# Attention with 16 heads of 64: norming three of four batches between the units of the batch before

## Chip, core and metric

The kernel runs on one core of one Trainium2 chip. The metric is the device time of one execution in microseconds (us). Shown are the median of three runs and one profiled execution. Engines: TensorE (PE; PEld is its weight load), VectorE (DVE), ScalarE (ACT), GpSimd (POOL), SyncE (SP).

## What is computed

A model of four layers, each a cross attention and a feed-forward net, on x of 4 batches x 512 tokens x 256, with a context of 512 x 192 per batch. Everything is float32. The sublayer that changes is the attention of the second layer, and what it needs of the routed net before it:

```python
x = x + _L0_ffn_ref(_layernorm(x), ...)        # each token: two of eight experts, weighted
x = x + _L1_xattn_ref(_layernorm(x), ctx_768, Wq, Wk, Wv, Wo, bo)
# _layernorm: (x - mean) / sqrt(var + 1e-5) over the 256 columns
# _L1_xattn_ref: 16 heads of 64
#   q, k, v = x @ Wq, context @ Wk, context @ Wv
#   out = softmax(q k^T / 8) v, heads joined;  out @ Wo + bo
```

## The kernel before

The experts of the net before write one row per token and expert into `sorted_y` in HBM. `wide_head_attention` begins with a call of `layer_norm` (line 506) with `results`: GpSimd gathers, by indirect DMA, the two rows of each token (16 tiles of 128 tokens, two gathers each, 32 in all, line 267), and VectorE adds them, weighted, to `k.x` (line 201), batch by batch. Then it takes the statistics of the rows (line 206), and after the last batch the aggregates (line 210), ScalarE's square root (line 257), a reciprocal with one Newton step (lines 217 to 221), and the normed rows (line 236; two tiles by GpSimd, line 273). TensorE turns these, and VectorE and ScalarE copy the turned rows into `k.xT` (line 193). SyncE loads the weights meanwhile (`load_weights`).

A new block follows, with its own order written out for each engine. GpSimd scales `wq` (line 548), clears `k_lo`, and adds the bias `bo` to all 16 tiles of `k.x` (line 551). Then all engines go through units: a unit is one head and one tile of 128 queries, 64 units to a batch, 256 in all. `SLOTS` numbers the steps of the loop; in slot i TensorE turns the probabilities of unit i - 5, makes the scores of unit i, mixes values with the probabilities of earlier units, and does what `extras(i)` lists: the projections of q, k and v for the next packet of two heads, in slots 1, 3 and 5 of each eight (I call the place in the eight units 0 to 7), and output projections, four of them every 32 slots, from slot 44 on. VectorE, in its slot, takes the maximum of unit i's scores (line 745), the inverse sum of unit i - 2 (line 750), the low parts of projections (lines 717, 725, 729) and of turned probabilities (line 740). ScalarE does the exponents (line 688) and the high parts. GpSimd multiplies the probabilities with the inverse (line 555). There are two banks for scores; four banks form a ring (`ring_bank`, `ring_free`) for turned probabilities and projections, in the order of the dictionary `at`.

Of the kernel before, what the change touches and what calls it, by code (L numbers as in the profile page):

```python
# [19 lines left out]
I32 = mybir.dt.int32  # L20
# [118 lines left out]

def layer_norm(nc, k, eps, eps_again=None, rows=None, rows_too=False, add_norm=False, results=None, early=None):  # L140

# [6 lines left out]
    with ExitStack() as ctx:  # L148
        sb, sem, pool_sem = tensors(nc, ctx, k)
        stats, moments = sb("ln_stats", [P, TILES, 6]), sb("ln_moments", [P, TILES, 2])  # L150
        v, s, r, w, rstd = (sb("ln_" + n, [P, TILES]) for n in ("var", "std", "inv", "work", "rstd"))
        v2, rboth = sb("ln_var_again", [P, TILES]), sb("ln_rstd_both", [P, TILES])
        result = rows if rows is not None else sb("ln_result", [P, TILES, D])
        once = result if eps_again is None else sb("ln_once", [P, TILES, D]) if add_norm else None
        turn = rows is None or rows_too
# [4 lines left out]
        if results is not None:  # L160
            sorted_y, places, weights = results
            y = sb("results_of_tokens", [P, TILES, 2, D])
            gathered = [pool_sem(f"gathered{b}") for b in range(BATCH)]
        block = ctx.enter_context(nc.Block())
        rounds = 1 if eps_again is None else 2
        factors = rstd if rounds == 1 else rboth
        BY_POOL = [] if add_norm else [6, 12]
        BY_DVE = [t for t in range(TILES) if t not in BY_POOL]
        ADD_BY_POOL = 11
# [10 lines left out]
        def _(dve):  # L180
# [13 lines left out]

            for b in range(BATCH):
                tiles = range(BT * b, BT * (b + 1))
                if results is not None:
                    dve.wait_ge(gathered[b], 16 * 2 * BT)
                    for n in range(2):
                        for t in tiles:  # L200
                            dve.scalar_tensor_tensor(k.x[:, t, :], y[:, t, n, :], weights[:, t, n:n + 1], k.x[:, t, :],
                                                     ALU.mult, ALU.add).then_inc(chain, 1)
                        done += BT
                        dve.wait_ge(chain, done)
                for t in tiles:
                    dve.bn_stats(stats[:, t, :], k.x[:, t, :]).then_inc(chain, 1)
                done += BT
            dve.wait_ge(chain, done)
            for t in range(TILES):
                dve.bn_aggr(moments[:, t, :], stats[:, t, :]).then_inc(chain, 1)  # L210
            done += TILES
            dve.wait_ge(chain, done)
# [25 lines left out]
            if add_norm:  # L238
                for t in range(TILES):
                    dve.tensor_scalar(once[:, t, :], k.x[:, t, :], moments[:, t, 0:1], rstd[:, t:t + 1],  # L240
                                      ALU.subtract, ALU.mult).then_inc(once_done, 1)
                for t in range(ADD_BY_POOL, TILES):
                    dve.wait_ge(once_done, t + 1)
                    dve.tensor_tensor(k.x[:, t, :], k.x[:, t, :], once[:, t, :], ALU.add)
            for b in range(BATCH if turn else 0):
                keep(b)

        @block.scalar
        def _(act):
            def keep(b):  # L250
                for c in range(0, DC, 2):
                    act.wait_ge(turned, DC * b + c + 1)
                    act.activation(batch_columns(b, c), k.ps[:, DC * b + c, :], ACT.Copy).then_inc(copied_act, 1)

            for n, var in enumerate((v, v2)[:rounds]):
                act.wait_ge(var_ready, n + 1)
                act.activation(s[:], var[:], ACT.Sqrt).then_inc(std_ready, 1)
            for b in range(BATCH if turn else 0):
                keep(b)

        if BY_POOL or add_norm or results is not None:
            @block.gpsimd
            def _(pool):
                if results is not None:
                    for t in range(TILES):
                        for n in range(2):
                            pool.indirect_dma_start(out=y[:, t, n, :], out_offset=None, in_=sorted_y,
                                                    in_offset=bass.IndirectOffsetOnAxis(ap=places[:, t, n:n + 1], axis=0))\
                                .then_inc(gathered[t // BT], 16)
                if BY_POOL:  # L270
                    pool.wait_ge(factors_ready, 1)
                for t in BY_POOL:
                    pool.tensor_scalar(result[:, t, :], k.x[:, t, :], moments[:, t, 0:1], factors[:, t:t + 1],
                                       ALU.subtract, ALU.mult).then_inc(normed_pool, 1)
                for t in range(ADD_BY_POOL if add_norm else 0):
                    pool.wait_ge(once_done, t + 1)
                    pool.tensor_tensor(k.x[:, t, :], k.x[:, t, :], once[:, t, :], ALU.add)

        if turn:
            @block.tensor  # L280
            def _(pe):
                for b in range(BATCH):
                    for c in range(DC):
# [163 lines left out]
def wide_head_attention(nc, k, wq, wk, wv, wo, bo, results):  # L447
# [14 lines left out]


    OUT_AT = GROUP * P_UNITS + MIX_LAG + 2

    def extras(i):
        found = []
        if i == -1:
            found += [("q", 0), ("k", 0)]
        if i == 0:  # L470
            found += [("v", 0)]
        n, r = divmod(i, P_UNITS)
        if i >= 0 and r in (1, 3, 5) and n + 1 < PACKETS:
            found.append(("qkv"[r // 2], n + 1))
        n, r = divmod(i - OUT_AT, GROUP * P_UNITS)
        if n >= 0 and r in range(0, 2 * BT, 2) and n < PACKETS // GROUP:
            found.append(("out", BT * n + r // 2))
        return found
# [12 lines left out]
    with ExitStack() as ctx:  # L491
        sb, sem, _ = tensors(nc, ctx, k)
        wq_sb, wk_sb, wv_sb = (sb("wq", [P, DC, heads * head_dim]), sb("wk", [CP, CC, heads * head_dim]),
# [11 lines left out]

        layer_norm(nc, k, 1e-5, results=results, early=load_weights)
        q_both, k_hi, k_lo = (sb(n, [P, 2 * QK_SETS, SEQ], F32R) for n in ("q_both", "k_hi", "k_lo"))
# [11 lines left out]
        turned, turn_hi, ring_free = sem("turned"), sem("turn_hi"), sem("ring_free")  # L519
        mixed, shifted, merged, out_done = sem("mixed"), sem("shifted"), sem("merged"), sem("out_done")  # L520
        block = ctx.enter_context(nc.Block())

# [23 lines left out]
        def _(pool):  # L546
            pool.wait_ge(loaded, ALL_LOADED)
            pool.tensor_scalar(wq_sb[:], wq_sb[:], scale, 1.0, ALU.mult, ALU.mult).then_inc(scaled_q, 1)
            pool.memset(k_lo[:].bitcast(F32), 0.0).then_inc(zeroed, 1)
            for t in range(TILES):  # L550
                op = pool.tensor_tensor(k.x[:, t, :], k.x[:, t, :], bo_sb[:], ALU.add)
            op.then_inc(biased, 1)
            for u in range(UNITS):
                wait_apart(pool, inverted, u + 1, passed)
                pool.tensor_scalar(probs[:, u % PROBS, :], probs[:, u % PROBS, :], inv[:, u % 8:u % 8 + 1], 1.0,  # L555
                                   ALU.mult, ALU.mult).then_inc(normed, 1)

        @block.tensor
        def _(pe):
# [9 lines left out]
            def project_qk(kind, n):  # L569
                b, m = n // CHUNKS, n % CHUNKS  # L570
                bank, cols, tokens = ring_bank((kind, n)), slice(m * P, (m + 1) * P), slice(b * SEQ, (b + 1) * SEQ)
                if kind == "q":
                    pairs = [(wq_sb[:, c, cols], k.xT[:, c, tokens]) for c in range(DC)]
# [15 lines left out]
            def project_out(n):  # L589
# [8 lines left out]
                mm.then_inc(out_done, 1)  # L598

            def project(item):  # L600
                kind, n = item
                if kind == "v":
                    project_v(n)
# [107 lines left out]
        def _(dve):  # L711
            def take(item):
# [7 lines left out]
                elif kind == "k":  # L720
# [3 lines left out]
                    for (hi, r), (lo, _) in zip(halves(k_hi, n), halves(k_lo, n)):  # L724
                        op = dve.tensor_tensor(lo[r, :], k.ps[r, bank_of(item), :], hi[r, :].bitcast(F32), ALU.subtract)
                    op.then_inc(ring_free, 1)
                elif kind == "v":
                    dve.wait_ge(v_hi, n + 1)
                    dve.tensor_tensor(v_part(n, 1), v_in_bank(n), v_part(n, 0).bitcast(F32), ALU.subtract).then_inc(ring_free, 1)
                else:  # L730
                    dve.wait_ge(out_done, n + 1)
                    if n == 0:
                        dve.wait_ge(biased, 1)
                    t = BT * (n // (BT * CHUNKS // GROUP)) + n % BT
# [17 lines left out]
            def add_parts(h):  # L752
# [4 lines left out]
                dve.tensor_tensor(part, k.ps[here, O_BANKS[h % 2], :], part, ALU.add).then_inc(merged, 1)  # L757

            for i in SLOTS:
                j = i - MIX_LAG - 1  # L760
                if 0 <= j < UNITS and (j + 1) % BT == 0:
# [2082 lines left out]
```

## Time and profile before

| | us |
|---|---|
| median of 3 runs | 3265.92 (3261.57 to 3266.76) |
| the profiled execution | 3272.51 |
| its span in the trace | 3271.1 |
| busy: TensorE, VectorE | 2692.8 (82%), 2337.6 (71%) |
| busy: ScalarE, GpSimd | 1862.0 (57%), 1293.1 (40%) |

Shares are means over the whole model; the changed stage lies between 534 and about 1205 us of the span. A busy TensorE there is not TensorE at its peak: the ends of matmuls are modelled.

### The profile page before, as it was taken

To read this page: it belongs to the slowest core of one execution; us is meant where nothing else is said; L and a number is where in the kernel's file an instruction comes from. 1 tells how busy PE (TensorE), PEld (TensorE's weight loads), DVE (VectorE), ACT (ScalarE), POOL (GpSimd) and SP (SyncE) were. 2 spreads that over 40 slices of the span, in tenths; PEclk is the share of its full clock that TensorE was granted. 3 is DMA by queue.
4 is the path that set the end of the run, shared out by engine and by line. 5 is a ranking of instruction groups with operands and counts; after the bars stand their busy time and mean duration, and the time that the engine had idled before them with its cause. 6 is when DMAs were issued, how large, how long until landed. Compare 5 with 4: busy or idle time off the path is not lost. (4 is left out here: it accounts for less than half of the span.)

```text
span 3271.1 us, 52411 instructions
## 1 busy us (share of the span) xinstructions
PE 2692.8 (82%) x17556; PEld 2303.1 (70%) x17564; DVE 2337.6 (71%) x4943; ACT 1862.0 (57%) x3899; POOL 1293.1 (40%) x1164
## 2 busy tenths in 40 slices
PE   7748994699999984799569999999437966999936
PEld 4438994587877873799548888888416955888823
DVE  5435664688888874466568888888585655999978
ACT  1116772477777751577347777777133425899923
POOL 0056886332222225688642222222104735444500
PEclk9959997899999995899879999999658988999968
DMA  4016664000000011676410000000015534333010
GB/s 129 26 53 221 220 222 144 18 14 14 17 14 16 15 33 42 202 225 225 140 30 15 15 15 15 15 15 15 26 34 156 126 66 84 72 78 69 10 41 24
DMA packets 174151, 238.10 MB, mean 73 GB/s; under 512 B 27248, under 2 KB 135016, under 8 KB 173952
## 3 DMA queue, kind: packets, MB, share of 16 engines
q1 hardware_dynamic: 149152, 198.23, 20.9%
q0 software_dynamic: 12288, 25.31, 3.2%
q10 hardware_dynamic: 12512, 12.06, 1.1%
q8 instruction: 107, 1.75, 0.2%
q14 instruction: 92, 0.75, 0.1%
HBM read 172.68 MB, written 45.56 MB: 67 GB/s over the span
## 5 line engine op out<-in xcount | busy, mean ns | idle before, releaser
L555 POOL TENSOR_SCALAR probs<-probs,inv 128x512 f32<-128x512 f32 x256 | 177.2, 692 | 415.5 <-DVE inv L750 415.5
L2385 ACT ACTIVATE banks<-banks,bias 128x256 f32<-128x256 f32 (+1 forms) x432 | 191.8, 477 | 254.2 <-PE banks L2307 254.1
L2460 DVE CAST a_hi<-banks 128x512 fp32r<-128x512 f32 x248 | 171.0, 690 | 228.8 <-ACT banks L2385 227.6
L949 POOL TENSOR_SCALAR probs<-probs,inv 128x1088 f32<-128x1088 f32 x128 | 150.1, 1173 | 461.5 <-DVE inv L1243 461.5
L1427 POOL TENSOR_SCALAR probs<-probs,inv 128x512 f32<-128x512 f32 x256 | 177.3, 693 | 202.4 <-DVE inv L1651 202.4
L745 DVE TENSOR_REDUCE neg_max<-banks 128x1 f32<-128x512 f32 x256 | 175.7, 686 | 97.2 <-PE banks L618 96.6
L1222 DVE TENSOR_TENSOR probsT_lo<-banks,probsT_hi 128x512 fp32r<-128x512 f32 (+1 forms) x320 | 201.4, 634 | 16.1 <-ACT probsT_hi L1142 8.8
L1646 DVE TENSOR_REDUCE neg_max<-banks 128x1 f32<-128x512 f32 x256 | 175.9, 688 | 20.1 <-PE banks L1487 17.3
L1563 ACT ACTIVATE probs<-banks,neg_max 128x512 f32<-128x512 f32 x256 | 178.1, 696 | 19.1 <-DVE neg_max L1646 18.6
L688 ACT ACTIVATE probs<-banks,neg_max 128x512 f32<-128x512 f32 x256 | 176.2, 689 | 22.0 <-DVE neg_max L745 20.1
L1142 ACT ACTIVATE probsT_hi<-banks 128x512 fp32r<-128x512 f32 (+1 forms) x320 | 169.3, 554 | 17.5 <-PE banks L1069 13.6
L2462 DVE TENSOR_TENSOR a_lo<-banks,a_hi 128x512 fp32r<-128x512 f32 x248 | 171.5, 692 | 8.5
L1069 PE MATMUL banks<-ident,probs 128*128 128x128 f32 x1152 | 168.2, 273 | 10.4 <-POOL probs L949 10.4
L740 DVE TENSOR_TENSOR probsT_lo<-banks,probsT_hi 128x512 fp32r<-128x512 f32 x256 | 174.2, 681 | 2.6 <-ACT probsT_hi L680 0.5
L1641 DVE TENSOR_TENSOR probsT_lo<-banks,probsT_hi 128x512 fp32r<-128x512 f32 x256 | 173.6, 678 | 0.7 <-ACT probsT_hi L1555 0.7
L1069 PEld LDWEIGHTS banks<-ident,probs 128*128 128x128 f32 x1152 | 137.4, 141 | 47.8 <-issue 15.6
L1555 ACT ACTIVATE probsT_hi<-banks 128x512 fp32r<-128x512 f32 x256 | 154.3, 603 | 28.5 <-PE banks L1494 28.5
L680 ACT ACTIVATE probsT_hi<-banks 128x512 fp32r<-128x512 f32 x256 | 151.9, 594 | 21.5 <-PE banks L624 21.5
L2250 POOL TENSOR_TENSOR w_lo<-xT,w_hi 128x1024 fp32r<-128x1024 f32 x52 | 124.8, 2400 | 90.3 <-ACT w_hi L2349 90.3
L1226 DVE TENSOR_REDUCE main_max<-banks 128x1 f32<-128x1024 f32 x128 | 155.5, 1215 | 4.2 <-PE banks L1058 4.1
L1494 PE MATMUL banks<-ident,probs 128*128 128x128 f32 x1024 | 154.5, 273 | 0.7 <-DVEq L1604 0.4
L624 PE MATMUL banks<-ident,probs 128*128 128x128 f32 x1024 | 153.7, 272 | 0.0
(418 smaller groups left out, 9740.1 us busy)
## 6 DMA issues: line engine op xcount, KB each, us to landing
first_raw<-in_L_ffn_W SPq DMA_DIRECT2D x32, 1024.0 KB, 6.4
xT<-in_L_ffn_W SPq DMA_DIRECT2D x30, 1024.0 KB, 6.2
first_raw<-in_L_ffn_fc_w SPq DMA_DIRECT2D x24, 1024.0 KB, 7.2
xT<-in_L_ffn_fc_w SPq DMA_DIRECT2D x22, 1024.0 KB, 6.2
rows<-sorted_x SPq DMA_DIRECT2D x46, 256.0 KB, 2.7
sorted_y<-y ACTq DMA_DIRECT2D x46, 256.0 KB, 3.1
k_hi<-k_hi SPq DMA_DIRECT2D x64, 128.0 KB, 2.3
k_hi<-k_hi SPq DMA_DIRECT2D x32, 256.0 KB, 3.4
```

The source lines that it names most:

```text
L555: pool.tensor_scalar(probs[:, u % PROBS, :], probs[:, u % PROBS, :], inv[:, u % 8:u % 8 + 1], 1.0, ALU.mult, ALU.mult).then_inc(normed, 1)
L688: act.activation(probs[:, u % PROBS, :], k.ps[:, u % S_SETS, :], ACT.Exp, bias=neg_max[:, u % 8:u % 8 + 1], accum_out=den[:, u % 8:u % 8 + ...
L740: dve.tensor_tensor(pT_lo[to], k.ps[:, bank_of(("turn", u)), :].rearrange("p (t q) -> p t q", q=P), pT_hi[to].bitcast(F32), ALU.subtract). ...
L745: dve.tensor_reduce(neg_max[:, u % 8:u % 8 + 1], k.ps[:, u % S_SETS, :], AX.X, ALU.max, negate=True).then_inc(maxed, 1)
L1069: mm = pe.transpose(k.ps[:, bank_of(item), cols], probs[:, v % PROBS, t * P:(t + 1) * P], k.ident[:])
L1222: dve.tensor_tensor(pT_lo[to], src, pT_hi[to].bitcast(F32), ALU.subtract).then_inc(ring_free, 1)
L1427: pool.tensor_scalar(probs[:, u % PROBS, :], probs[:, u % PROBS, :], inv[:, u % 8:u % 8 + 1], 1.0, ALU.mult, ALU.mult).then_inc(normed, 1)
L1563: act.activation(probs[:, u % PROBS, :], k.ps[:, u % S_SETS, :], ACT.Exp, bias=neg_max[:, u % 8:u % 8 + 1], accum_out=den[:, u % 8:u % 8 + ...
L1641: dve.tensor_tensor(pT_lo[to], k.ps[:, bank_of(("turn", u)), :].rearrange("p (t q) -> p t q", q=P), pT_hi[to].bitcast(F32), ALU.subtract). ...
L1646: dve.tensor_reduce(neg_max[:, u % 8:u % 8 + 1], k.ps[:, u % S_SETS, :], AX.X, ALU.max, negate=True).then_inc(maxed, 1)
L2385: op = act.activation(up_of, up_of, act_fn, bias=bias[:, u, f:f + 1])
L2462: dve.tensor_tensor(a_lo[g % RING][:, :EACH * B], up_of, a_hi[g % RING][:, :EACH * B].bitcast(F32), ALU.subtract).then_inc(split_done, 1)
```

## The change

`layer_norm` gets the number of batches that it norms; the attention calls it with one. The gathers, additions, norm, turning and bias of batches 1 to 3 go into the attention's block. GpSimd issues their 24 gathers after its normalizations of units 2 to 9 (batch 1), and every second unit from 12 to 42 (batches 2 and 3), and adds the bias to each batch's four tiles late. VectorE does one step of `prepare` at the head of each slot, from slot 20 of the batch before: eight additions, four statistics, aggregates and a first guess of the inverse root from the bits of the variance, three slots with a Newton step each, and four normed tiles. The first guess is half the variance's bits taken from a constant, in integers. TensorE turns them in slots 41 and 43 as new items "x" of the ring, and VectorE copies them into `k.xT` one slot later. Batch 0 keeps ScalarE's root in `layer_norm`.

```diff
-def layer_norm(nc, k, eps, ..., results=None, early=None):
+def layer_norm(nc, k, eps, ..., results=None, early=None, batches=BATCH):
+    tiles_n = batches * BT
...
-        BY_POOL = [] if add_norm else [6, 12]
-        BY_DVE = [t for t in range(TILES) if t not in BY_POOL]
+        BY_POOL = [] if add_norm or batches < BATCH else [6, 12]
+        BY_DVE = [t for t in range(tiles_n) if t not in BY_POOL]
...
 (wide_head_attention)
+    PREP_AT = 20
+    STATS_AT, AGGR_AT, NORM_AT, TURN_X_AT, BIAS_AT = 8, 12, 16, 21, 27
+    MAGIC_ROOT = 1597463007.0
+    def prep(i):
+        b, r = divmod(i - PREP_AT, heads * BT)
+        return (b + 1, r) if 0 <= b < BATCH - 1 else (0, -1)
...
+        b, r = prep(i)
+        if r in (TURN_X_AT, TURN_X_AT + 2):
+            found.append(("x", DC * b + (r - TURN_X_AT) // 2))
...
-        layer_norm(nc, k, 1e-5, results=results, early=load_weights)
+        layer_norm(nc, k, 1e-5, results=results, early=load_weights, batches=1)
...
 (GpSimd)
-            for t in range(TILES):
-                op = pool.tensor_tensor(k.x[:, t, :], k.x[:, t, :], bo_sb[:], ALU.add)
-            op.then_inc(biased, 1)
+            gather_at = [*range(2, 2 + 2 * BT), *range(12, 12 + 8 * BT, 2)]
+            for t in range(BT):
+                add_bias(t)
             for u in range(UNITS):
                 wait_apart(pool, inverted, u + 1, passed)
                 pool.tensor_scalar(probs[...], probs[...], inv[...], 1.0, ALU.mult, ALU.mult).then_inc(normed, 1)
+                if u in gather_at:
+                    gather(2 * BT + gather_at.index(u))
+                b, r = prep(u)
+                if r in range(BIAS_AT, BIAS_AT + BT):
+                    if r == BIAS_AT:
+                        wait_apart(pool, x_normed, BT * b, passed)
+                    add_bias(BT * b + r - BIAS_AT)
 (TensorE)
+            def turn_x(n):
+                b, c, bank = n // DC, n % DC, ring_bank(("x", n))
+                pe.wait_ge(x_normed, BT * b)
+                for t in range(BT):
+                    mm = pe.transpose(k.ps[:, bank, t * P:(t + 1) * P], normal[:, t, c * P:(c + 1) * P], k.ident[:])
+                mm.then_inc(x_turned, 1)
 (VectorE)
+                elif kind == "x":
+                    b, c = divmod(n, DC)
+                    dve.wait_ge(x_turned, n - DC + 1)
+                    dve.tensor_copy(k.xT[:, c, b * SEQ:(b + 1) * SEQ], k.ps[:, bank_of(item), :]).then_inc(ring_free, 1)
...
+            def step(op):       # counts, and waits for the operation
...
+            def prepare(b, r):
+                t = BT * b + r % BT
+                if r in range(0, 2 * BT):
+                    n = r // BT
+                    if r == 0:
+                        dve.wait_ge(gathered[b], 16 * 2 * BT)
+                    if n:
+                        dve.wait_ge(added, 2 * BT * (b - 1) + r % BT + 1)
+                    dve.scalar_tensor_tensor(k.x[:, t, :], y[:, t - BT, n, :], weights[:, t, n:n + 1], k.x[:, t, :],
+                                             ALU.mult, ALU.add).then_inc(added, 1)
+                elif r in range(STATS_AT, STATS_AT + BT):
+                    dve.wait_ge(added, 2 * BT * (b - 1) + BT + r % BT + 1)
+                    dve.bn_stats(stats[:, r % BT, :], k.x[:, t, :]).then_inc(added_stats, 1)
+                elif r == AGGR_AT:
+                    dve.wait_ge(added_stats, BT * b)
+                    for m in range(BT):
+                        op = dve.bn_aggr(moments[:, m, :], stats[:, m, :])
+                    step(op)
+                    step(dve.tensor_scalar(var[:], moments[:, :, 1], 1e-5, None, ALU.add))
+                    step(dve.tensor_scalar(rstd[:].bitcast(I32), var[:].bitcast(I32), 1, None, ALU.logical_shift_right))
+                    step(dve.tensor_scalar(rstd[:].bitcast(I32), rstd[:].bitcast(I32), -1.0, MAGIC_ROOT, ALU.mult, ALU.add))
+                elif r in range(AGGR_AT + 1, AGGR_AT + 4):
+                    step(dve.tensor_tensor(rwork[:], rstd[:], rstd[:], ALU.mult))
+                    step(dve.tensor_tensor(rwork[:], rwork[:], var[:], ALU.mult))
+                    step(dve.tensor_scalar(rwork[:], rwork[:], -0.5, 1.5, ALU.mult, ALU.add))
+                    step(dve.tensor_tensor(rstd[:], rstd[:], rwork[:], ALU.mult))
+                elif r in range(NORM_AT, NORM_AT + BT):
+                    m = r - NORM_AT
+                    dve.tensor_scalar(normal[:, m, :], k.x[:, BT * b + m, :], moments[:, m, 0:1], rstd[:, m:m + 1],
+                                      ALU.subtract, ALU.mult).then_inc(x_normed, 1)
             for i in SLOTS:
+                b, r = prep(i)
+                if r >= 0:
+                    prepare(b, r)
```

## Rows read from the trace of the kernel before

**Rows 1.** Two stretches: length; busy of PE, PEld, DVE, ACT, POOL; clock; DMA.
```profile
650.00:702.00 52.00, 50.35 (x313) 40.78 (x312) 45.69 (x94) 41.35 (x94) 16.62 (x24) 1.00 0.07 16
702.00:720.00 18.00, 18.00 (x112) 15.64 (x111) 13.28 (x29) 11.61 (x27) 4.18 (x7) 1.00 0.07 16
```

**Rows 2.** Timeline of GpSimd, 534 to 592 us: start, duration, what, idle before.
```profile
534.14 0.99 POOL L267 DMA_INDIRECT results_of_tokens<-sorted_y,places  x1 [15.43 <-POOLq L2134]
...
573.30 0.95 POOL L267 DMA_INDIRECT results_of_tokens<-sorted_y,places  x1 [0.30 <-issue]
...
591.72 1.90 POOL L548 TENSOR_SCALAR wq<-wq 128x2048 f32<-128x2048 f32 x1 [5.11 <-POOLq L148]
```

**Rows 3.** Timeline of VectorE, 549 to 592 us.
```profile
549.57 3.42 DVE L201 SCALAR_TENSOR_TENSOR x<-results_of_tokens,weights,x 128x256 f32<-128x256 f32 x8 [18.85 <-DMA results_of_tokens<-sorted_y,places]
553.02 1.41 DVE L206 BATCH_NORM_STATS2 ln_stats<-x 128x6 f32<-128x256 f32 x4
...
580.96 1.17 DVE L210 BATCH_NORM_AGGREGATE ln_moments<-ln_stats 128x2 f32<-128x6 f32 x16
...
582.97 0.18 DVE L218 TENSOR_TENSOR ln_work<-ln_var,ln_inv 128x16 f32<-128x16 f32 x1
583.18 0.17 DVE L219 TENSOR_TENSOR ln_work<-ln_work,ln_inv 128x16 f32<-128x16 f32 x1
...
583.94 5.07 DVE L236 TENSOR_SCALAR ln_result<-x,ln_moments,ln_rstd 128x256 f32<-128x256 f32 x14 [0.16 <-DVE ln_rstd L221]
588.93 2.46 DVE L193 COPY xT<-banks 128x512 f32<-128x512 f32 x4
```

**Rows 4.** Timeline of SyncE's queue, 500 to 630 us.
```profile
536.68 5.75 SPq L504 DMA_DIRECT2D bo<-in_L_xattn_bo  x1
```

**Rows 5.** DMA issues from 530 to 620 us, the last number: us to landing.
```profile
bo<-in_L_xattn_bo SPq DMA_DIRECT2D x1, 128.0 KB, 16.1
```

**Rows 6.** Waits from 649.8 to 705.1 us: us in total, times, longest.
```profile
DVE neg_max L745 <- PE banks L618: 6.8, 11, 0.7
```

**Rows 7.** Timeline of VectorE, 649.8 to 668 us, maxima of units 4, 6, 1, 2, 4.
```profile
649.87 0.69 DVE L745 TENSOR_REDUCE neg_max<-banks 128x1 f32<-128x512 f32 x1 [0.74 <-PE banks L618]
...
654.95 0.69 DVE L745 TENSOR_REDUCE neg_max<-banks 128x1 f32<-128x512 f32 x1 [0.47 <-PE banks L618]
...
659.43 0.68 DVE L745 TENSOR_REDUCE neg_max<-banks 128x1 f32<-128x512 f32 x1
...
662.22 0.69 DVE L745 TENSOR_REDUCE neg_max<-banks 128x1 f32<-128x512 f32 x1 [0.72 <-PE banks L618]
...
667.23 0.69 DVE L745 TENSOR_REDUCE neg_max<-banks 128x1 f32<-128x512 f32 x1 [0.72 <-PE banks L618]
```

**Rows 8.** Timelines of ScalarE, TensorE and GpSimd, 657 to 660 us.
```profile
657.53 0.69 ACT L688 ACTIVATE probs<-banks,neg_max 128x512 f32<-128x512 f32 x1 [0.58 <-DVE neg_max L745]
658.12 0.19 ACT L688 ACTIVATION_READ_ACCUMULATOR probs<-banks,neg_max 128x1 f32 x1
...
657.98 0.60 PE L624 MATMUL banks<-ident,probs 128*128 128x128 f32 x4
658.36 0.50 PE L617 MATMUL banks<-k_hi,q_both 128*128 128x512 f32 x1
...
659.02 0.69 POOL L555 TENSOR_SCALAR probs<-probs,inv 128x512 f32<-128x512 f32 x1 [0.56 <-DVE inv L750]
```

**Rows 9.** Single lines, whole span: duration ns min/median/max, first and last start.
```profile
L240 DVE TENSOR_SCALAR ln_once<-x,ln_moments,ln_rstd x16: 401/948/959, 1228.0 to 1238.9; 128x256 f32<-128x256 f32 x16
...
L277 POOL TENSOR_TENSOR x<-x,ln_once x11: 904/907/965, 1228.5 to 1237.2; 128x256 f32<-128x256 f32 x11
...
L551 POOL TENSOR_TENSOR x<-x,bo x16: 713/718/727, 595.3 to 605.6; 128x256 f32<-128x256 f32 x16
...
L555 POOL TENSOR_SCALAR probs<-probs,inv x256: 691/692/700, 612.5 to 1198.3; 128x512 f32<-128x512 f32 x128
...
  DVE inv L750: 415.5, 255
```

More of the change, by code:

```diff
@@ L136, in _, with layer_norm @@
                                     k.ps[:CP, CC * b + c, :]).then_inc(copied, 1)
-def layer_norm(nc, k, eps, eps_again=None, rows=None, rows_too=False, add_norm=False, results=None, early=None):
+def layer_norm(nc, k, eps, eps_again=None, rows=None, rows_too=False, add_norm=False, results=None, early=None, batches=BATCH):
+    tiles_n = batches * BT
     with ExitStack() as ctx:
         sb, sem, pool_sem = tensors(nc, ctx, k)
[L150 to L154, printed above, removed]
+        stats, moments = sb("ln_stats", [P, tiles_n, 6]), sb("ln_moments", [P, tiles_n, 2])
+        v, s, r, w, rstd = (sb("ln_" + n, [P, tiles_n]) for n in ("var", "std", "inv", "work", "rstd"))
+        v2, rboth = sb("ln_var_again", [P, tiles_n]), sb("ln_rstd_both", [P, tiles_n])
+        result = rows if rows is not None else sb("ln_result", [P, tiles_n, D])
+        once = result if eps_again is None else sb("ln_once", [P, tiles_n, D]) if add_norm else None
         turn = rows is None or rows_too
@@ L161, in layer_norm @@
             sorted_y, places, weights = results
-            y = sb("results_of_tokens", [P, TILES, 2, D])
-            gathered = [pool_sem(f"gathered{b}") for b in range(BATCH)]
+            y = sb("results_of_tokens", [P, tiles_n, 2, D])
+            gathered = [pool_sem(f"gathered{b}") for b in range(batches)]
         block = ctx.enter_context(nc.Block())
@@ L193, in keep @@
                     dve.tensor_copy(batch_columns(b, c), k.ps[:, DC * b + c, :]).then_inc(copied_dve, 1)
-            for b in range(BATCH):
+            for b in range(batches):
                 tiles = range(BT * b, BT * (b + 1))
@@ L208, in _ @@
             dve.wait_ge(chain, done)
-            for t in range(TILES):
+            for t in range(tiles_n):
                 dve.bn_aggr(moments[:, t, :], stats[:, t, :]).then_inc(chain, 1)
-            done += TILES
+            done += tiles_n
             dve.wait_ge(chain, done)
@@ L238, in _ @@
             if add_norm:
-                for t in range(TILES):
+                for t in range(tiles_n):
                     dve.tensor_scalar(once[:, t, :], k.x[:, t, :], moments[:, t, 0:1], rstd[:, t:t + 1],
                                       ALU.subtract, ALU.mult).then_inc(once_done, 1)
-                for t in range(ADD_BY_POOL, TILES):
+                for t in range(ADD_BY_POOL, tiles_n):
                     dve.wait_ge(once_done, t + 1)
                     dve.tensor_tensor(k.x[:, t, :], k.x[:, t, :], once[:, t, :], ALU.add)
-            for b in range(BATCH if turn else 0):
+            for b in range(batches if turn else 0):
                 keep(b)
@@ L257, in _ @@
                 act.activation(s[:], var[:], ACT.Sqrt).then_inc(std_ready, 1)
-            for b in range(BATCH if turn else 0):
+            for b in range(batches if turn else 0):
                 keep(b)
@@ L264, in _ @@
                 if results is not None:
-                    for t in range(TILES):
+                    for t in range(tiles_n):
                         for n in range(2):
@@ L281, in _ @@
             def _(pe):
-                for b in range(BATCH):
+                for b in range(batches):
                     for c in range(DC):
@@ L491, in wide_head_attention @@
     with ExitStack() as ctx:
-        sb, sem, _ = tensors(nc, ctx, k)
+        sb, sem, pool_sem = tensors(nc, ctx, k)
         wq_sb, wk_sb, wv_sb = (sb("wq", [P, DC, heads * head_dim]), sb("wk", [CP, CC, heads * head_dim]),
@@ L504, in load_weights @@
             sp.dma_start(bo_sb[:], bo.rearrange("(a n) -> a n", a=1).to_broadcast([P, D])).then_inc(loaded, 16)
-        layer_norm(nc, k, 1e-5, results=results, early=load_weights)
+        layer_norm(nc, k, 1e-5, results=results, early=load_weights, batches=1)
+        sorted_y, places, weights = results
+        y = sb("results_of_tokens", [P, TILES - BT, 2, D])
+        normal = sb("normal_rows", [P, BT, D])
+        stats, moments = sb("stats", [P, BT, 6]), sb("moments", [P, BT, 2])
+        var, rwork, rstd = (sb("prep_" + n, [P, BT]) for n in ("var", "work", "rstd"))
         q_both, k_hi, k_lo = (sb(n, [P, 2 * QK_SETS, SEQ], F32R) for n in ("q_both", "k_hi", "k_lo"))
@@ L520, in wide_head_attention @@
         mixed, shifted, merged, out_done = sem("mixed"), sem("shifted"), sem("merged"), sem("out_done")
+        gathered = [pool_sem(f"gathered{b}") for b in range(BATCH)]
+        added, counted = sem("results_added"), sem("prep_steps")
+        x_normed, x_turned, added_stats = sem("x_normed"), sem("x_turned"), sem("prep_stats")
         block = ctx.enter_context(nc.Block())
@@ L549, in _, with add_bias, gather @@
             pool.memset(k_lo[:].bitcast(F32), 0.0).then_inc(zeroed, 1)
-            for t in range(TILES):
-                op = pool.tensor_tensor(k.x[:, t, :], k.x[:, t, :], bo_sb[:], ALU.add)
-            op.then_inc(biased, 1)
+            def add_bias(t):
+                pool.tensor_tensor(k.x[:, t, :], k.x[:, t, :], bo_sb[:], ALU.add).then_inc(biased, 1)
+            def gather(j):
+                t, n = divmod(j, 2)
+                pool.indirect_dma_start(out=y[:, t - BT, n, :], out_offset=None, in_=sorted_y,
+                                        in_offset=bass.IndirectOffsetOnAxis(ap=places[:, t, n:n + 1], axis=0))\
+                    .then_inc(gathered[t // BT], 16)
+            gather_at = [*range(2, 2 + 2 * BT), *range(12, 12 + 8 * BT, 2)]
+            for t in range(BT):
+                add_bias(t)
             for u in range(UNITS):
@@ L571, in project_qk @@
                 bank, cols, tokens = ring_bank((kind, n)), slice(m * P, (m + 1) * P), slice(b * SEQ, (b + 1) * SEQ)
+                if n % CHUNKS == 0 and b and kind == "q":
+                    pe.wait_ge(ring_free, taken(("x", DC * b + DC - 1)))
                 if kind == "q":
@@ L598, in project_out @@
                 mm.then_inc(out_done, 1)
+            def turn_x(n):
[4 more added lines that the diff above has]
+                mm.then_inc(x_turned, 1)
             def project(item):
                 kind, n = item
-                if kind == "v":
+                if kind == "x":
+                    turn_x(n)
+                elif kind == "v":
                     project_v(n)
@@ L731, in take @@
                     dve.wait_ge(out_done, n + 1)
-                    if n == 0:
-                        dve.wait_ge(biased, 1)
+                    if n % BT == 0:
+                        dve.wait_ge(biased, BT * (n // (BT * CHUNKS // GROUP) + 1))
                     t = BT * (n // (BT * CHUNKS // GROUP)) + n % BT
@@ L757, in add_parts @@
                 dve.tensor_tensor(part, k.ps[here, O_BANKS[h % 2], :], part, ALU.add).then_inc(merged, 1)
+            steps = 0
+            def step(op):
+                nonlocal steps
+                op.then_inc(counted, 1)
+                steps += 1
+                dve.wait_ge(counted, steps)
+            def prepare(b, r):
[28 more added lines that the diff above has]
+                                      ALU.subtract, ALU.mult).then_inc(x_normed, 1)
```

## Prediction

> **What bounds the kernel now.** I read four views, in this order: the table of stretches, the timeline from the end of the stage before to the first unit, the waits of the unit loop, and its timeline by engine. In the table of stretches [rows 1] the reader is to see two kinds of loop time. Where no output projection runs (650 to 702 us), TensorE is busy 50.35 us of 52.00 and VectorE 45.69; where one runs (702 to 720 us), TensorE fills all 18.00 us and VectorE only 13.28. So TensorE sets the pace of the loop, and VectorE is close behind it except around the output projections.
>
> Ahead of the loop stands a stretch in which TensorE has nothing. GpSimd issues 32 gathers from 534.14 to 574.25 us, one every 1.25 us [rows 2]. VectorE starts on batch 0 at 549.57 us, when that batch's eight gathers have landed, and must then wait for each later batch; its last aggregates begin at 580.96, the normed rows at 583.94, the last copy to xT ends at 591.39 [rows 3], and GpSimd's scaling of wq, the first work of the attention block, begins at 591.72 [rows 2]. The whole chain is on the path: nothing of the attention can start before it.
>
> **What the change takes from that stretch.** Batch 0 keeps its eight gathers, so its first addition stays at 549.57 (the gathers ahead of it in the queue are the same; what followed them could at most have slowed it). From there: eight additions 3.42, four statistics 1.41, to 554.43 [rows 3]. Four aggregates instead of sixteen, 4 x 1.17/16 = 0.29, to 554.72. From the end of the aggregates to the first normed tile took 1.81 us (582.13 to 583.94), and ScalarE's root stays in it: 556.53. Four normed tiles at 5.07/14 = 0.36 each, 1.45, to 557.98. From the last normed tile of VectorE (589.01) to the scaling of wq took 2.71 us; that holds transposes, one or more copies and the block's end, and I keep it whole: 560.7. The weights that GpSimd also waits for are not later: the last of them, bo, was issued from 536.68 to 542.43 and landed 16.1 us after issue [rows 4, 5], 558.5 at the latest. So the start comes 591.7 - 560.7 = 31.0 us sooner. Twelve of the 16 bias additions leave this place too, but these ended well before the first normalization by GpSimd was due, so I count nothing for them. The 24 gathers move onto GpSimd between its normalizations: 0.95 + 0.30 us each beside 0.69, 1.94 in a unit that has one. GpSimd idles 415.5 us in this loop [rows 9]; a result is needed by TensorE three slots after the inverse, so the delay of one gather is covered. Were it not, each of the 24 would cost up to 1.25 us, 30 us in all. Twelve late bias additions of 0.72 [rows 9] are covered likewise, an output projection wanting them only 60 units later.
>
> **What the change puts into the loop.** Per batch, VectorE gets, in slots 20 to 44 of the batch before: eight additions 3.42, four statistics 1.41, four aggregates and three more small steps 0.29 + 3 x 0.21, twelve Newton steps at 0.21 (582.97 to 583.18 is one) 2.52, four normed tiles 1.45, two copies of 2.46/4 each 1.23 [rows 3]. Sum 10.95 us. The first steps on integer bits have no row; I take the 0.21 of the other small steps.
>
> What covers it? In these slots (649.8 to 705.1 us for batch 1; the pattern recurs) VectorE waits 6.8 us in all, for TensorE's scores [rows 6]. The output projections, where it has more room, begin only at slot 44. So at least 10.95 - 6.8 = 4.15 us per batch cannot be hidden. Whether all 6.8 can be used depends on where they lie. Each period of eight units has three waits, 0.72, 0.72 and 0.47 us, ahead of its units 2, 4 and 6, because TensorE then projects q, k and v; from the maximum of unit 6 to that of unit 1 VectorE has none (654.95 to 659.43) [rows 7]. Lateness that arises elsewhere is carried into the next wait. It stops TensorE at unit 7: there ScalarE's exponent has waited 0.58 us for VectorE's maximum and starts at once behind it (657.53), and TensorE's scores two units later (658.36) follow as that exponent's read ends, at 658.31 [rows 8].
>
> I book this slot by slot, adding each step, taking off a wait at units 2, 4 and 6 and paying what is left at unit 7. Slots 20 to 23 (0.43 each): the first falls into its wait, the others leave 0.8. Slots 24 to 31 (four additions, four statistics): 3.1 less 1.94 leaves 1.2, and 0.5 more for the shared port (below), 1.7. Slots 32 to 39: aggregates 0.9, Newton steps 3 x 0.84, four tiles 1.45 and 0.5 for the port make 5.4, less 1.94 leaves 3.5. Together 6.0 us per batch. The copies of slots 42 and 44 follow TensorE's own transposes, and VectorE's waits there grow by as much; I count them as covered, else 1.23. The transposes are new TensorE work inside a full loop: two groups of four at 0.38 (657.98 to 658.36) [rows 8], 0.8. Sum 6.8 us per batch, 20.4 for three.
>
> **A port that VectorE and GpSimd share.** In another stage, 16 instructions by which VectorE norms 128x256 from SBUF to SBUF took 948 ns in the middle and 401 at least, while GpSimd added tiles beside it at 907 instead of 718 ns [rows 9]. In the loop today GpSimd's normalization takes 691 to 700 ns throughout: VectorE's operations there read PSUM, and nothing collides. The additions, the products of the Newton steps and the normed tiles are of the colliding kind. GpSimd's instruction runs for 0.69 of each 2.17 us (eight units in 17.36, from 649.87 to 667.23 [rows 7]), and begins just behind the inverse, so that a step that opens a bare slot (units 0 and 1) meets its end by some 0.28 us (659.02 + 0.69 against 659.43 [rows 7, 8]); that is the 0.5 per period above. The Trainium skill (SBUF — State Buffer, section "SBUF: two separate sides") speaks against the change here: a VectorE operation with two SBUF inputs and a GpSimd operation that reads SBUF take the port pair in turns, each for a whole instruction. By that rule the sum would be that of the third rival below if they always met, and 1.0 us per batch less if never; the 948 ns agree with it. VectorE's additions ran no slower beside gathers, 3.42 for eight, so the gathers themselves are not priced.
>
> **The sum.** The profiled execution took 3272.51 us, of which 3271.1 are its span; 3272.51 - 31.0 + 20.4 = 3261.9. It lies 6.6 us above the median of the runs shown. By the median, 3265.92 - 31.0 + 20.4 = 3255.3, which I give as 3255.
>
> **The rivals.** First, all waits are used and lateness runs on into the output projections: 4.15 x 3 = 12.5, so 3247. For it: the waits are regular, and scores, exponents and transposes are buffered. Against it: the wait ahead of slot 20 is too early for any backlog, and the Newton steps come all in a row.
>
> Second, nothing is covered: TensorE is delayed by every step, because only two score banks lie between the engines. 10.95 + 0.8 = 11.75, for three 35.3, so 3270. For it: ScalarE and TensorE stand tight at unit 7. Against: the exponents of units 1, 3 and 5 wait for the copies of q, k and v anyway.
>
> Third, and slower: the shared port. If each of the eight additions, four tiles and four groups of small steps meets a GpSimd instruction, each pays between 0.345 (the other stage's 11.28/16 = 0.705 per tile against 0.36) and 0.69; at 0.52 that is 8.3 in place of the 1.0 in the 6.8, 14.1 in all, times three 42.3, so 3277. It decides from 31.0/3 = 10.3 us per batch onward. For it: the 948 ns. Against: GpSimd is busy in under a third of the loop.
>
> Fourth, the start shrinks by less: batch 0's chain could meet a colder TensorE or a later block end. Each microsecond there counts once; 5 us would give 3260.
>
> **How the numbers follow.** Forecast 0.45 (its own range 3249 to 3262), all covered 0.22, nothing covered 0.14, the port 0.11, a weaker start 0.08. A measurement here cannot tell less than about 0.2% (6.5 us) from no change, so faster means under 3259.4 and slower over 3272.5. The forecast is faster for 0.36 of its 0.45, the first rival wholly, the fourth for half: 0.62. Same gets 0.09 of the forecast, 0.09 of the second, 0.03 of the fourth: 0.21. Slower is the port, 0.05 of the second and 0.01 of the fourth: 0.17. The range is 3243 to 3276: 4 us under the full cover, since batch 0's rows may also land a little sooner, and up to the port's lower price.
>
> **What would show it.** Scaling of wq begins near 560.7 us after eight gathers; else the first term is wrong. The 24 slots from slot 20 on take about 58 us instead of today's 52.1 (three periods of 17.36), and VectorE waits for scores for under 2 us of it instead of 6.8. Additions and normed tiles stay near 0.48 and 0.40 us each; if they read 0.7 to 1.2, the port decides. GpSimd's results keep arriving before TensorE asks; a wait of TensorE for them in slots 2 to 9 would prove the gathers too long. The prediction is wrong if a batch's slots stretch by over 10 us, or by under 4.

## The result and the profile after

The changed kernel takes 3254.99 us (median of 6 runs, 3252.41 to 3256.91) against 3267.05 us before (6 runs): ratio 0.9964, 95% interval 0.9952 to 0.9976, so 8 to 16 us faster. The forecast was 3255, with a range of 3243 to 3276.

The profiled span fell by 20.1 us, from 3271.1 to 3251.0, but that is more than the change did. I cut both traces at the first gather and at the first statistics of the next norm: the stage takes 668.2 us (530.86 to 1199.10) instead of 677.9 (534.14 to 1212.01), 9.6 less. The other 10.5 us lie before and behind it, where the two programs do the same work; from the last maximum to the end of the span, the nine profiled executions of this study lie between 2068.5 and 2075.7 us in no order. I therefore compare kernels by the stage.

The start answers to [rows 2, 3]. GpSimd after (start, duration, what, idle before):

```profile
530.86 0.99 POOL L269 DMA_INDIRECT results_of_tokens<-sorted_y,places  x1 [15.41 <-POOLq L2235]
...
539.66 0.95 POOL L269 DMA_INDIRECT results_of_tokens<-sorted_y,places  x1 [0.30 <-issue]
557.09 1.90 POOL L572 TENSOR_SCALAR wq<-wq 128x2048 f32<-128x2048 f32 x1 [16.49 <-POOLq L150]
```

And VectorE after:

```profile
546.35 3.38 DVE L203 SCALAR_TENSOR_TENSOR x<-results_of_tokens,weights,x 128x256 f32<-128x256 f32 x8 [18.89 <-DMA results_of_tokens<-sorted_y,places]
549.76 1.41 DVE L208 BATCH_NORM_STATS2 ln_stats<-x 128x6 f32<-128x256 f32 x4
551.20 0.38 DVE L212 BATCH_NORM_AGGREGATE ln_moments<-ln_stats 128x2 f32<-128x6 f32 x4
...
553.26 1.39 DVE L238 TENSOR_SCALAR ln_result<-x,ln_moments,ln_rstd 128x256 f32<-128x256 f32 x4 [0.16 <-DVE ln_rstd L223]
556.07 0.69 DVE L195 COPY xT<-banks 128x512 f32<-128x512 f32 x1 [1.42 <-PE banks L290]
```

From the first gather to the scaling of `wq` are 26.23 us instead of 57.58, 31.35 less (booked: 31.0). From there to the first maximum of the loop it takes 1.0 us more than before, 13.92 for 12.92. The reader sees why in TensorE's first projection, four matmuls in 3.75 us, where they took 2.97 before (first before, then after):

```profile
593.76 2.97 PE L577 MATMUL banks<-xT,wq 128*128 128x512 f32 x4 [3.79 <-POOL wq L548]
```
```profile
553.73 2.30 PE L290 MATMUL banks<-ident,ln_result 128*128 128x128 f32 x8 [27.06 <-DVE ln_result L238]
559.14 3.75 PE L622 MATMUL banks<-xT,wq 128*128 128x512 f32 x4 [3.11 <-POOL wq L572]
```

and in the granted clock (last column but two) of the 4 us at the end of the turning and of the 4 us behind them, first before, then after:

```profile
588.00:592.00 4.00, 1.97 (x19) 1.73 (x16) 3.40 (x8) 1.53 (x3) 0.28 (x1) 1.00 0.00 0
592.00:596.00 4.00, 2.24 (x4) 1.16 (x5) 0.00 (x0) 0.00 (x0) 4.00 (x3) 0.82 0.00 2
```
```profile
553.00:557.00 4.00, 2.30 (x8) 1.48 (x8) 2.17 (x6) 0.60 (x1) 0.00 (x0) 0.50 0.00 2
557.00:561.00 4.00, 1.86 (x3) 0.86 (x4) 0.00 (x0) 0.00 (x0) 3.91 (x3) 0.50 0.01 2
```

After the change TensorE turns 8 blocks ahead of the pause instead of 32, and stays at the lower of its levels (0.50 of 2.4 GHz, 1.2). The price is not fixed, though. The seven kernels of the experiments below start in the same way, and their first projection, too, takes 3.46 to 3.75 us; yet the way from the scaling of `wq` to the first maximum takes them from 12.48 us (557.03 to 569.51, without the norm) to 14.58 us (557.82 to 572.40, gathers first), against 12.92 in the one trace of before. So the 1.0 us is what this trace paid; over all eight it lies between 0.4 us less than before and 1.7 us more.

The loop is best measured from the start of the first maximum to that of the last. Single line of that maximum, before and after (duration ns min/median/max, first and last start us):

```profile
L745 DVE TENSOR_REDUCE neg_max<-banks x256: 672/684/693, 604.6 to 1195.4; 128x1 f32<-128x512 f32 x128
```
```profile
L803 DVE TENSOR_REDUCE neg_max<-banks x256: 662/682/693, 571.0 to 1182.5; 128x1 f32<-128x512 f32 x128
```

To two decimals 590.73 us before and 611.45 after: 20.7 us longer (booked: 20.4). So -31.35 + 1.0 + 20.7 = -9.6 us, the stage's own difference. Where the 20.7 lie is seen in two stretches after (length; busy of TensorE, its loads, VectorE, ScalarE, GpSimd; clock; DMA), the 24 slots with VectorE's steps for batch 1, and 24 slots of the same kind without:

```profile
616.20:675.10 58.90, 52.95 (x322) 41.75 (x321) 55.86 (x129) 42.92 (x95) 29.11 (x36) 1.00 0.16 41
698.50:750.50 52.00, 50.34 (x314) 40.72 (x313) 45.76 (x94) 41.44 (x94) 17.34 (x25) 1.00 0.07 16
```

The second is that of [rows 1] again. In the first VectorE is busy for 55.86 us of 58.90, 10.1 us more than in the second, while the length grows by 6.8, from the 52.1 of the same slots before; slots 44 to 51 take another 0.25 us. The waits of the first stretch answer to [rows 6] (us in total, times, longest):

```profile
ACT probs L742 <- DVE neg_max L803: 9.9, 14, 1.0
...
PE banks L671 <- ACT probs L742: 5.3, 10, 0.8
...
PEld banks L678 <- POOL probs L591: 1.2, 2, 1.0
DVE neg_max L803 <- PE banks L672: 1.2, 1, 1.2
```

Of the 6.8 us in [rows 6], 5.8 stand ahead of the maxima of these 24 slots, the rest ahead of the next two; 1.2 are left after. Before, from 649.8 to 705.1 us, the first two waits of the list above were short:

```profile
ACT probs L688 <- DVE neg_max L745: 1.7, 3, 0.6
PE banks L617 <- ACT probs L688: 1.6, 6, 0.3
```

Now ScalarE waits 9.9 us for VectorE, and TensorE 5.3 for ScalarE: VectorE sets the pace. The third line of the list was not expected: TensorE waits for GpSimd's probabilities. In the whole loop it does so six times, 3.6 us. GpSimd has itself been waiting, for VectorE's inverse, which stands behind the inserted steps in VectorE's queue. The gathers are not the reason: the last of them begins at 676.9 us, and four of the six waits come later, from 785 us on.

Single lines after, weighted additions, normed tiles, first product of a Newton step, GpSimd's multiplication, to be held against [rows 9]:

```profile
L833 DVE SCALAR_TENSOR_TENSOR x<-results_of_tokens,weights,x x24: 464/644/879, 615.4 to 948.5; 128x256 f32<-128x256 f32 x24
```
```profile
L854 DVE TENSOR_SCALAR normal_rows<-x,moments,prep_rstd x12: 393/469/534, 655.6 to 978.0; 128x256 f32<-128x256 f32 x12
```
```profile
L848 DVE TENSOR_TENSOR prep_work<-prep_rstd x9: 151/395/399, 646.5 to 968.4; 128x4 f32<-128x4 f32 x9
```
```profile
L591 POOL TENSOR_SCALAR probs<-probs,inv x256: 687/692/925, 578.9 to 1185.4; 128x512 f32<-128x512 f32 x128
```

The port shows: a product of 128x4 takes 0.16 us alone, and 0.40 when GpSimd is at work. One such pair, GpSimd's multiplication and VectorE's product, from their timelines:

```profile
646.22 0.69 POOL L591 TENSOR_SCALAR probs<-probs,inv 128x512 f32<-128x512 f32 x1 [1.59 <-DVE inv L808]
```
```profile
646.53 0.40 DVE L848 TENSOR_TENSOR prep_work<-prep_rstd 128x4 f32<-128x4 f32 x1
```

The product begins inside the multiplication and ends 0.02 us behind it. GpSimd's longest multiplication is now 925 ns, where 700 was the limit.

### The profile page after: what moved, and what is told of

Read it like the earlier page. It is cut to its first block and busy times, and to the rows that moved or that the text cites. A ratio compares the mean times of both kernels' runs of the same rounds, so it can differ in the third digit from the quotient of the medians.

```text
span 3251.0 us, 52485 instructions
## 1 busy us (share of the span) xinstructions
PE 2690.5 (83%) x17556; PEld 2295.1 (71%) x17564; DVE 2350.0 (72%) x4993; ACT 1863.2 (57%) x3896; POOL 1293.0 (40%) x1162
## 5 line engine op out<-in xcount | busy, mean ns | idle before, releaser
L1243 ACT ACTIVATE probsT_hi<-banks 128x512 fp32r<-128x512 f32 (+1 forms) x320 | 169.4, 554 | 17.5 <-PE banks L1170 13.6
L1170 PE MATMUL banks<-ident,probs 128*128 128x128 f32 x1152 | 168.2, 273 | 10.5 <-POOL probs L1050 10.5
```

Source lines behind the costliest of these rows:

```text
L1170: mm = pe.transpose(k.ps[:, bank_of(item), cols], probs[:, v % PROBS, t * P:(t + 1) * P], k.ident[:])
```

## The experiments

All loops below are first maximum to last maximum, as above; the times in the fences are rounded to 0.1 us, those in the text are not.

**Is it VectorE's and TensorE's work at all, or the gathers?** This one leaves the additions and the norm of batches 1 to 3 out, with the turning and the copies, so that their attention reads what stood in `xT`; gathers and late biases stay.

```diff
-        if r in (TURN_X_AT, TURN_X_AT + 2):
-            found.append(("x", DC * b + (r - TURN_X_AT) // 2))
...
-                if r >= 0:
-                    prepare(b, r)
+                if r == 0:
+                    dve.wait_ge(gathered[b], 16 * 2 * BT)
```

> Leaves out the additions, statistics, norm, turning and copies of batches 1 to 3 (their attention then reads what stood in xT); gathers and late bias additions stay. The loop, from the start of the first maximum to that of the last, took 590.7 us before and 611.5 us after the change. If all of the 20.7 us comes from VectorE's steps and TensorE's transposes, the loop is back at 590.7 within 0.5 us. If GpSimd's gathers, late bias additions or the gathers' traffic hold units up, it stays 2 us or more above that.

```profile
L797 DVE TENSOR_REDUCE neg_max<-banks x256: 673/682/694, 569.5 to 1159.6; 128x1 f32<-128x512 f32 x128
```

590.10 us: the loop is that of before. The 24 gathers, spread over units, and the late biases cost nothing.

**Is it the port?** The step stands behind the maximum of its slot, not ahead of it; GpSimd has then finished.

```diff
-                b, r = prep(i)          # ahead of add_parts and maximum
-                if r >= 0:
-                    prepare(b, r)
...
                     maximum(i)
+                b, r = prep(i)
+                if r >= 0:
+                    prepare(b, r)
                 if 0 <= i - 2 < UNITS:
                     invert(i - 2)
```

> Each step of the norm stands behind the slot's maximum instead of ahead of it, so that it meets no multiplication of GpSimd, which follows the inverse. Theory of the shared port as a small term: the weighted additions read about 0.47 us throughout instead of 0.64 in the middle, which gives back 24 x 0.15 + 6 x 0.25 + 12 x 0.06, about 6 us of VectorE's time, and the loop is 3 to 7 us shorter than 611.5, as the maximum itself is not held up either. Rival, that only the sum of work against VectorE's waits counts: 611.5 less than 2 us. Rival, that a later inverse makes TensorE wait for GpSimd: longer than 611.5.

```profile
L803 DVE TENSOR_REDUCE neg_max<-banks x256: 668/681/693, 571.6 to 1178.4; 128x1 f32<-128x512 f32 x128
```
```profile
L833 DVE SCALAR_TENSOR_TENSOR x<-results_of_tokens,weights,x x24: 467/471/485, 617.4 to 945.7; 128x256 f32<-128x256 f32 x24
```

606.77 us, 4.7 less. The additions now take 467 to 485 ns throughout: the collisions are gone, and the loop is shorter by 1.6 us per batch. Summed over the 24 additions, 12 tiles and 9 first products, VectorE's busy time falls by 5.8 us (23.3 to 17.5), of which the loop gives back 4.7. The maximum also comes sooner here, which isn't separated from it, so the port's share is at most those 4.7. The whole kernel took 3251.05 us in its one run.

**Is it the sum of the work, or where it stands?** First the same steps 12 slots later, so that the Newton steps and normed tiles meet the output projections:

```diff
-    PREP_AT = 20
+    PREP_AT = 32
```

> The same steps begin at slot 32 instead of 20, so that the Newton steps and normed tiles fall into slots 45 to 51, where output projections leave VectorE 6.3 us of waits. Theory of cover: some 5 us per batch more is covered, the loop is 10 to 15 us shorter than 611.5 (596 to 601). Theory that each step costs its length wherever it stands: within 2 us of 611.5.

```profile
L803 DVE TENSOR_REDUCE neg_max<-banks x256: 662/681/693, 571.6 to 1171.8; 128x1 f32<-128x512 f32 x128
```

600.21 us, 11.2 less than 611.45, with the same instructions. The time of a step depends on its slot. Then the steps only in slots that begin with a wait of VectorE, and the rest beside the output projections:

```diff
-    PREP_AT = 20
+    STEPS_AT = {14: [0], 18: [1], 20: [2], 22: [3], 26: [4], 28: [5], 30: [6], 34: [7],
+                36: [8], 38: [9], 42: [10], 44: [11], 45: [12], 46: [13], 47: [14], 49: [15],
+                50: [16, 17], 51: [18, 19], 53: [21], 55: [23], 56: [27], 57: [28], 58: [29], 59: [30]}
     def prep(i):
-        b, r = divmod(i - PREP_AT, heads * BT)
-        return (b + 1, r) if 0 <= b < BATCH - 1 else (0, -1)
+        b, at_slot = divmod(i, heads * BT)
+        return (b + 1, STEPS_AT.get(at_slot, [])) if 0 <= b < BATCH - 1 else (0, [])
...
```

> The same steps, one in each slot ahead of which VectorE waits (units 2, 4 and 6 of eight: slots 14, 18, 20, 22, 26, 28, 30, 34, 36, 38, 42, 44), and aggregates, Newton steps and normed tiles in slots 45 to 51 beside the output projections; transposes in slots 53 and 55. Theory of cover: only TensorE's transposes (0.8 us per batch) and a remainder of about 1 us per batch are left: loop 593 to 598 us, total 13 to 18 us below the changed kernel's 3255. Theory that each step costs its length: 611.5 again. Theory that the port decides: between, 602 to 608, as collisions do not go away.

Maximum, the stretch of 24 slots that answers to the first above, and the additions:

```profile
L807 DVE TENSOR_REDUCE neg_max<-banks x256: 669/681/694, 569.7 to 1164.1; 128x1 f32<-128x512 f32 x128
```
```profile
614.80:667.00 52.20, 50.53 (x314) 40.81 (x314) 49.91 (x103) 41.63 (x94) 29.52 (x36) 1.00 0.18 46
```
```profile
L837 DVE SCALAR_TENSOR_TENSOR x<-results_of_tokens,weights,x x24: 472/660/675, 601.4 to 946.6; 128x256 f32<-128x256 f32 x24
```

594.48 us, 17.0 less. The kernel takes 3239.97 us (5 runs, 3238.96 to 3240.90), ratio to before 0.9913 (0.9899 to 0.9926): it beats the kernel before and the changed one. The reader should see two things. The 24 slots have their 52 us of before again although VectorE does 4.1 us more in them, and ScalarE waits 1.7 us for VectorE's maxima there, as before. And the additions still collide with GpSimd, at 660 ns in the middle: there the collision falls into a wait and costs nothing. What decides is cover; the port only makes uncovered steps longer. TensorE's waits for GpSimd are gone as well, here and with the steps 12 slots later: they came from where VectorE's steps stood.

**What is left of it?** As the last, without the turning and the copies, so that `xT` keeps what stood there.

```diff
-        for r in found_steps:
-            if r in (TURN_X_AT, TURN_X_AT + 2):
-                found.append(("x", DC * b + (r - TURN_X_AT) // 2))
...
```

> As the version with the steps in VectorE's waits (loop 594.5 us), but leaves out TensorE's turning of batches 1 to 3 and the copies to xT (their attention then reads what stood there). If the 1.3 us per batch that this version still costs are the transposes and their copies, the loop is at 590.1 to 591.0, that of before; if they are a late step of VectorE, it stays at 594.

```profile
L802 DVE TENSOR_REDUCE neg_max<-banks x256: 669/682/693, 573.5 to 1164.3; 128x1 f32<-128x512 f32 x128
```

590.76 us, before's loop to 0.03 us. So turning and copying cost 3.7 us for three batches, 1.24 each, and every other step can be hidden. In the version with them, TensorE takes 0.43 and 0.44 us from the start of a group of four transposes to its next instruction (694.10 to 694.53, 697.29 to 697.73), 0.87 of the 1.24. The other 0.4 us were not separated; behind the first copy a maximum comes late, and ScalarE waits 1.2 us for it, which points to the copies.

**What do the change's other two parts bring?** The 24 gathers ahead of the first unit instead of between units:

```diff
+            for j in range(2 * BT, 2 * TILES):
+                gather(j)
             for u in range(UNITS):
...
-                if u in gather_at:
-                    gather(2 * BT + gather_at.index(u))
```

> The 24 gathers of batches 1 to 3 are issued in a row ahead of GpSimd's first normalization instead of between units. At 1.25 us each they end 30 us after the bias, some 14.6 us after the first normalization was due. If spreading them is what keeps them off the path, the loop is 10 to 15 us longer than the changed kernel's 611.5. If the later units make the lag good, it is longer by under 3 us.

```profile
L803 DVE TENSOR_REDUCE neg_max<-banks x256: 661/683/694, 572.4 to 1196.6; 128x1 f32<-128x512 f32 x128
```
```profile
PE banks L678 <- POOL probs L593: 11.6, 1, 11.6
```

(The second fence: a wait between 570 and 630 us.) 624.18 us, 12.7 more than 611.45: TensorE waits once, 11.6 us, for the first normalized probabilities. Spreading is worth that.

And ScalarE's root for batches 1 to 3:

```diff
-                    step(...)   # guess from the bits, and three Newton steps
+                    dve.tensor_scalar(var[:], moments[:, :, 1], 1e-5, None, ALU.add).then_inc(var_ready, 1)
+                elif r == AGGR_AT + 2:
+                    dve.wait_ge(std_ready, b)   # then a reciprocal and four small steps
...
+                if r == AGGR_AT + 1:            # ScalarE, at the end of its slot
+                    act.wait_ge(var_ready, b)
+                    act.activation(std[:], var[:], ACT.Sqrt).then_inc(std_ready, 1)
```

> The inverse root of batches 1 to 3 by ScalarE's square root, a reciprocal and one Newton step instead of VectorE's guess from the bits and three steps. VectorE loses 14 small steps and gains 5 and a wait, some 1.9 us per batch in uncovered slots; ScalarE gets a root of 0.2 us and two table loads of 1.28 us each, per batch, in a slot whose exponent is not far from the path. If both are uncovered, the loop is 0 to 4 us longer than 611.5. If ScalarE's loads are covered by its waits, 4 to 6 us shorter.

```profile
L809 DVE TENSOR_REDUCE neg_max<-banks x256: 664/683/694, 571.1 to 1190.2; 128x1 f32<-128x512 f32 x128
```
```profile
646.86 1.28 ACT L768 ACT_TABLE_LOAD   x1
648.16 0.20 ACT L768 ACTIVATE prep_std<-prep_var 128x4 f32<-128x4 f32 x1
648.38 0.59 ACT L753 ACTIVATE oT<-banks 64x512 f32<-64x512 f32 x1
649.00 1.20 ACT L721 ACTIVATE q_both<-banks 64x512 fp32r<-64x512 f32 x2
650.21 1.28 ACT L744 ACT_TABLE_LOAD   x1
```

(The second fence: ScalarE's timeline in the first such slot.) 619.07 us, 7.6 more, outside both of the ranges expected. Both table loads lie between two exponents, 2.56 us; each batch's slots 28 to 35 grow by 1.7 to 2.9 us against the changed kernel. VectorE's smaller work earned nothing back that could be seen. The trace shows VectorE waiting there instead, first for the root and later, after TensorE has waited 2.9 us for an exponent, for scores:

```profile
648.39 0.18 DVE L852 RECIPROCAL prep_inv<-prep_std 128x4 f32<-128x4 f32 x1 [0.82 <-ACT prep_std L768]
...
657.90 0.69 DVE L809 TENSOR_REDUCE neg_max<-banks 128x1 f32<-128x512 f32 x1 [2.70 <-PE banks L674]
```

No run separates the two loads from the wait for the root.

## Why the prediction came out as it did

**The start** was booked at -31.0 and came at -31.35: the chain of batch 0 follows the rows step by step, with a sixteen-tile chain cut to four. The fourth rival, a colder TensorE, is seen in the first projection. In this trace it took 1.0 us back, so -30.35 in all; as that figure changes from trace to trace, from -0.4 to 1.7, no run shows it as a price of the change.

**VectorE's uncovered steps** were booked at 6.0 us per batch, waits and port included. Slots 20 to 40 grew by 5.6 us (44.30 to 49.92). The mechanism is shown from both sides: without the steps the loop is before's, and with the steps in the waits and beside the output projections only turning and copying remain. The size was in part luck: without the port 5.0 were booked, and where the collisions are gone, behind the maximum, these slots grew by 4.2 to 4.4 (to 48.47 to 48.71). By that run, this part was booked too high and the port too low. (A period's waits, booked at 1.94 us, add up to 1.91 by [rows 7], which moves no term.) The first rival (all waits used, 12.5 us for three batches) and the second (nothing covered, 35.3) are both refused by 20.7 in the changed kernel.

**The port** was booked at 1.0 us per batch inside those 6.0; taking the collisions away gave up to 1.6 back. It was undersized because I counted two bare places per period and 0.28 us each: additions of 0.65 to 0.88 us for 0.47 stand ahead of units 2, 4 and 6 as well. So one sign of the prediction failed: additions and normed tiles, which were to stay near 0.48 and 0.40 us, read 0.64 and 0.47 in the middle, between that and the 0.7 to 1.2 at which the port was to decide. The third rival, all meeting GpSimd (42 us), did not come. A product of 128x4 that takes 0.40 us for 0.16 and ends just behind GpSimd's multiplication agrees with the rule of the Trainium skill (SBUF — State Buffer, section "SBUF: two separate sides") that a VectorE operation with two SBUF inputs and a GpSimd operation that reads SBUF take the port pair in turns.

**Turning and copies** were booked at 0.8 us per batch with the copies covered. This term was too small: slots 41 to 51 grew by 1.4 us, and 1.24 us remain where everything else is hidden. The transposes alone come to 0.87 there; that the copies are not covered everywhere is likely for the rest, and not shown by a run.

So 5.6 + 1.4 = 7.0 per batch stood where 6.0 + 0.8 = 6.8 was booked (for three batches 21.1, of which the other slots gave 0.4 back); the close sum is in part luck, errors of opposite sign, as is 3255 itself, since the stage gave 9.6 us and the booked sum was 10.6, while the medians differ by 12.1.

**One step failed outright:** that GpSimd's results keep arriving before TensorE asks. In slots 2 to 9, with a gather in every unit, they do. But six times (twice per batch, 3.6 us in all) TensorE waited for them elsewhere, beside VectorE's late inverses. I had looked for the lateness in GpSimd's queue and not in VectorE's, where the inverse stands behind the inserted steps.

## What to carry to other kernels

Here work moved from a serial start into a full loop cost what the loop's second engine could not hide, and TensorE's own new work. So read, slot by slot, where that engine waits today, and put the moved steps there: the same instructions cost 20.7, 9.5 or 3.7 us here by placement alone. A step placed ahead of a value that others wait for delays it; placed behind the slot's maximum the steps together cost a quarter less here (16.0 us for 20.7). Before praising or blaming a total, cut both traces at the changed stage: half of this span's difference came from work that had not changed.

## What was not expected of the hardware

A VectorE product of 128x4 from SBUF took 0.40 us instead of 0.16 beside a GpSimd multiplication of 128x512, 2.5 times as long, where an addition of 128x256 took at most 1.9 times as long (0.88 for 0.47): the smallest operations lost most in proportion. After 8 transposes instead of 32 ahead of a pause, TensorE was at a granted clock of 0.50 for the next projection, 3.75 us instead of 2.97; when the clock rose after that differed from trace to trace. And two table loads in one slot of ScalarE, 2.56 us, with the root and VectorE's wait for it, lengthened the loop by up to 2.9 us a time although ScalarE is idle for a fifth of it.
